# Graph network layers: edge groups of 4 tiles in place of 8, and a tile lead of 18 turns in place of 22

## The diff under test

In `fast_layer` alone, a group of edge tiles for the index load, the feature load and the message write is 4 tiles in place of 8. The ring of loaded groups has 8 places in place of 4, so it still holds 32 tiles; the two message buffers hold 4 tiles each in place of 8. A tile leads its block by 18 turns in place of 22. `GET` and `PUT` keep their values. The three groups loaded ahead of the weights are 12 tiles in place of 24.

```diff
     starts, flag, loc = tab["starts"], tab["flag"], tab["loc"]
 
-    TILE = 22
+    GT, GSLOTS = 4, 8
+    GROUPS = -(-E // (P * GT))
+    TAIL = (E - (GROUPS - 1) * P * GT) // GT
+    TILE = 18
     SUM = GB + 9
     AHEAD = 5
     GET, ADD, PUT = 40, TILE + 1, 13
```

## The program it belongs to

```python
def _layer(h, efeat, src, dst, W1, b1, W2, b2, W3, b3):
    m = (h[src] + efeat) @ W1 + b1
    score = jnp.sum(h[dst] * m, axis=-1)
    smax = jax.ops.segment_max(score, dst, num_segments=N_NODES)
    smax = jnp.where(jnp.isfinite(smax), smax, 0.0)
    w = jnp.exp(score - smax[dst])
    denom = jax.ops.segment_sum(w, dst, num_segments=N_NODES)
    wsum = jax.ops.segment_sum(w[:, None] * m, dst, num_segments=N_NODES)
    neigh = wsum / jnp.maximum(denom, 1e-30)[:, None]
    deg = jax.ops.segment_sum(jnp.ones_like(score), dst, num_segments=N_NODES)
    self_msg = jnp.where((deg == 0)[:, None], h @ W3 + b3, h @ W2 + b2)
    x = self_msg + neigh
    return jnp.where(x >= 0, x, x * NEG_SLOPE)

h = _layer(x, edge_attr, src, dst, ...layer 0...)
h = _layer(h, edge_attr, src, dst, ...layer 1...)
x = _layernorm(x + h)
x = _layernorm(x + hyperbolic_aggregation(x, edge_weight, src, dst))
```

## The kernel as it stood

| what | before |
|---|---|
| time, median of 3 runs | 3220.87 us (3218.0 to 3229.15) |
| the profiled execution's own time | 3235.66 us |
| its span | 3233.9 us |
| VectorE (DVE) busy | 2665.3 us (82%) |
| TensorE (PE) busy | 2282.0 us (71%) |
| GpSimd (POOL) busy | 2091.8 us (65%) |
| ScalarE (ACT) busy | 1274.3 us (39%) |
| load of a 512 KB group of edge features, issue to landing, median | 4.0 us |
| first DVE score of a block, layer 1 | at 127.2 us |

### One profiled run, no edit

The page is one execution under the profiler, slowest core; times in us unless marked ns, Lnnn a source line. Parts: engine busy times, 40 slices in busy tenths (PEclk is TensorE's granted clock), DMA queues, the critical chain, the costliest instruction groups (busy, mean ns, idle before and its releaser), DMA issues. The chain is left out here.

```text
span 3233.9 us, 73716 instructions
## 1 busy us (share of the span) xinstructions
PE 2282.0 (71%) x16370; PEld 1911.0 (59%) x16370; DVE 2665.3 (82%) x13178; ACT 1274.3 (39%) x5090; POOL 2091.8 (65%) x2385
## 2 busy tenths in 40 slices
PE   2699999999976999999998635455550555555552
PEld 1488888888864888888887512222220555554542
DVE  6399999999983988998997769999991587877877
ACT  0344444444423444444454203333330244454545
POOL 1888777777408888887883017777775777766600
PEclk9999999999997999999999855555555787686875
DMA  1688877878636888887886234444422778787763
GB/s 37 181 237 235 234 232 232 235 226 239 193 106 181 234 235 230 245 240 224 238 242 176 75 116 160 160 152 147 149 97 67 200 197 234 203 225 214 198 172 111
DMA packets 601935, 607.14 MB, mean 188 GB/s; under 512 B 115570, under 2 KB 544804, under 8 KB 595354
## 3 DMA queue, kind: packets, MB, share of 16 engines
q1 hardware_dynamic: 548826, 523.48, 54.2%
q0 software_dynamic: 52672, 78.97, 9.7%
HBM read 419.48 MB, written 182.65 MB: 186 GB/s over the span
## 5 line engine op out<-in xcount | busy, mean ns | idle before, releaser
L1967 PE MATMUL r_p<-r_xg,r_A 128*128 128x128 f32 x2352 | 394.6, 338 | 362.1 <-DVE r_A L1839 362.1
L1967 PEld LDWEIGHTS r_p<-r_xg,r_A 128*128 128x128 f32 x2352 | 363.8, 245 | 393.1 <-DVE r_A L1839 393.0
L1284 POOL DMA_INDIRECT q_hs<-h,q_idx x392 | 426.7, 1089 | 201.4 <-DMA q_idx<-in_src_dram 135.6
L1796 POOL DMA_INDIRECT r_xa<-xtab,r_idx x392 | 435.8, 1112 | 181.6 <-issue 120.3
L1560 PE MATMUL q_pX<-q_hb,q_onehot 128*96 128x128 f32 x3128 | 483.6, 277 | 78.3 <-DVE q_prod L1343 75.9
L598 POOL DMA_INDIRECT src_sorted<-src_recs,p_pos x392 | 400.5, 1022 | 202.6 <-issue 105.5
L1394 DVE TENSOR_SCALAR q_A<-iota_n,q_place,q_acol 96x128 f32<-96x128 f32 x1564 | 522.5, 384 | 0.0
L1284 POOL DMA_INDIRECT q_hs<-in_x_dram,q_idx x392 | 408.2, 1041 | 161.8 <-DMA q_idx<-in_src_dram 96.7
L1581 PE MATMUL q_pO<-q_m,q_A 97*128 97x128 f32 (+1 forms) x3128 | 481.4, 276 | 0.0
L1467 ACT COPY q_mt<-q_pM 128x128 f32<-128x128 f32 (+1 forms) x784 | 207.8, 265 | 687.4 <-PE q_pM L1548 682.4
L1575 PE MATMUL q_pO<-q_w,q_hT 128*128 128x256 f32 x1564 | 473.1, 384 | 2.5 <-DVE q_pre L1401 1.3
(11 more groups left out here) (273 smaller groups left out, 4771.3 us busy)
## 6 DMA issues: line engine op xcount, KB each, us to landing
q_m<-g SPq DMA_DIRECT2D x782, 96.0 KB
h<-q_o SPq DMA_DIRECT2D x194, 256.0 KB
q_eg<-in_edge_attr_dram SPq DMA_DIRECT2D x96, 512.0 KB, 4.0
g<-q_mt SPq DMA_DIRECT2D x96, 512.0 KB
r_xg<-xs SPq DMA_DIRECT2D x196, 198.0 KB
q_rows<-rows SPq DMA_DIRECT2D x196, 192.0 KB
xtab<-p_a SPq DMA_DIRECT2D x12, 2112.0 KB
xs<-r_xa SPq DMA_DIRECT2D x48, 528.0 KB
```

What stands on the lines that cost most here:

```text
L1284: pool.indirect_dma_start(out=hs[0:p, r, c, :], out_offset=None, in_=hin, in_offset=bass.IndirectOffsetOnAxis(ap=idx[0:p, r, c:c + 1], axi ...
L1796: pool.indirect_dma_start(out=xa[0:p, r, c, :], out_offset=None, in_=xtab, in_offset=bass.IndirectOffsetOnAxis(ap=idx[0:p, r, c:c + 1], ax ...
L1967: last = nc.tensor.matmul(pR[k][:, h * P:(h + 1) * P], A[:, k, j, h * P:(h + 1) * P], xg[:, k, j, 0:P], start=(j == 0), stop=(j == SJ - 1))
```

## Expected

The prediction took VectorE to bound layer 1 and TensorE layer 2, with GpSimd busiest at each layer's start. From 3221 us it took 12 for the shorter start and 4 for row waits, added 3 for transfers: 3208 us, range 3190 to 3225.

## On the chip

The edit cost 3.2% of the run time.

The kernel became slower: 3324.06 us (median of 4 runs, 3319.63 to 3335.15) against 3221.85 us for the kernel before (median of 4 runs, the three earlier ones and one more), a ratio of 1.032 with a 95% interval of 1.0288 to 1.0351. The profiled execution took 3335.15 us, its span is 3333.4 us.

What follows compares the result with a forecast made beforehand.

Steps and rivals of the forecast that it cites:

- VectorE was said to set the pace of layer 1 and TensorE that of layer 2: Steady turns: VectorE in layer 1 and TensorE in layer 2, each busy 193 of 200 us, bound; their work stays unchanged.
- Cutting the lead by four tiles: Start of each layer: four tiles fewer before the first block, 6.7 us in layer 1, about 5.5 in layer 2, together 12.
- Shorter bursts on the queue: VectorE's waits for row loads, 10.5 us in 500 of layer 1, may shrink, worth perhaps 4 us in both layers.
- The doubled group transfers and waits on SyncE and the smaller packets: SyncE and DMA engines: twice the group transfers and waits, more and smaller packets, 3 us given back.
- The strongest way to the other side: ScalarE's copy waits for a message-buffer write: up to 59 us, giving 3267 us; slower by over 0.3% had chance 0.16.

## Looking back

### Why the prediction was wrong

The forecast was 3208 us, with a range from 3190 to 3225 us; the kernel took 3324.06 us, slower and not faster than the 3221.85 us before. The main cause of the loss is SyncE's program. SyncE issues every transfer of a layer but the gathers, one after the other, most of them taking 0.32 to 0.46 us of its time, and it loads the first edge of each block into a register (0.27 us at the median, some 0.7 us on average with the register operations and gaps around it). In the kernel before it stood still (gaps of over 0.15 us between its instructions) for only 13.4 of the 500 us from 300 to 800 us. Groups of 4 add 49 load pairs (indices and features) and 49 message writes to each layer. In the kernel after a load pair takes 1.00 us of SyncE's time at the median, with the waits in front of it, and a write 0.55 us: 1.55 us more in eight turns. In the steady stretch this is what was lost: eight turns took 18.1 us against 16.7, 1.4 us more, while SyncE's standing still fell by 0.2 us in eight turns (to 6.6 of 500 us). For a whole layer 49 times 1.55 us is an estimate of 76 us, but the turns between the first and the last score grew by 54 us. Some of the added loads run before the first score, SyncE's idle time shrank, and once the group loads had ended the last 30 message reads were issued in 5.7 us less than before in layer 1 and 7.5 us less in layer 2; why these were faster is open.

Two runs show it from both sides. Two more register loads in eight turns on SyncE, with every transfer as before, slowed the kernel before from 3234.8 to 3329.9 us. With the change kept whole and only the index and feature loads of the groups issued by ScalarE the kernel took 3183.9 us against the same 3234.8. The first of the two adds no transfer, so such a loss needs neither more transfers nor smaller packets.

Step by step:

- VectorE was said to set the pace of layer 1 and TensorE that of layer 2, with no work taken from or given to either. This is the step that failed. Busy shares of 193 of 200 us were taken for a bound. From 300 to 800 us VectorE's waits came to 16.0 us before, 10.5 of them for row loads that SyncE issues. With the index and feature loads moved from SyncE to ScalarE none of these 10.5 us was left; VectorE rose to 198 of 200 us in layer 1, and TensorE to 197 in layer 2. SyncE has no column in the windows, because issuing DMAs is not counted as busy. Its timeline showed it.
- Cutting the lead by four tiles was to bring the first block 6.7 us earlier in each layer. The number was met (6.7 us in layer 1, and 6.3 us less between the two layers' scores), but partly by luck: the first score waits for two things, and the lead moves only one of them. With the lead alone cut it came 0.9 us earlier, because VectorE stood 9.09 us for a row load that SyncE issues behind the message write of the second group of 8. With the groups alone halved it came 1.1 us earlier, because VectorE then stood 5.63 us for TensorE and its tiles. Only both together moved it by 6.7 us. That this reaches the end was not shown: with groups of 4, a lead of 22 and the write issued 17 turns ahead, the scores began 5.0 us later and the kernel took the same time within the intervals (ratio 1.0302 against 1.032 to the kernel before). SyncE issued the first hundred message reads in 212.2 us there and in 215.9 us in the change, which gives most of the start back; its instructions took longer in the change (171.4 against 167.8 us in sum over that stretch), and why is open.
- Shorter bursts on the queue were to shrink VectorE's waits for the row loads, worth 4 us. These waits grew from 10.5 to 53.2 us in 500 us. The rows came late because SyncE issued them late: they also grew, to 40.8 us, when only two register loads were added to its program.
- The doubled group transfers and waits on SyncE and the smaller packets were to cost 3 us. This is the term of the sum that was mis-sized: the turns grew by some 54 us a layer, 108 us in all. The runs put it on SyncE's program: two register loads in eight turns, with no packet changed, cost 95 us, and with the loads issued by ScalarE the kernel with the same smaller packets took 3183.9 us against 3234.8.
- The strongest way to the other side was named as ScalarE's wait for a message buffer. It exists, 8.4 us in 500 us, but is not the cause; that its price of 59 us came nearer to the measured loss than the forecast did is chance. The wait was large (162.2 us in 500) only with groups of 4, a lead of 22 and the write left at 13 turns ahead, where the buffer is wanted back in the turn of its write; that kernel took 1.0498 of the time before.

The Trainium skill's page "DMA: Bandwidth & Descriptors", section "Issuing engines are not separate DMA queues", says that transfers of several issuing engines run on the same DMA engines, and that spreading them saves only the sequencer's issue time, "usually small relative to the DMA itself". The traces agree on the single transfer (0.43 us of issue against 4.2 us to landing for a feature load before). But the sum over one engine's program was the bound here, and moving two kinds of its issues was worth the difference between ratios of 1.032 and 0.9855 to the kernel before.

### What to carry to other kernels

Before a change adds transfers, add up the instructions of the engine that issues them, register loads and waits included, and compare the sum with the length of a turn: an engine without a column of busy time can be the bound. When the busiest engines stand just short of full, as VectorE and TensorE did here with 193 of 200 us, look for one that feeds them all in program order. And when a lead or a group size changes, write down for each wait which turn it now looks at: a lead cut by four turns alone cost 13%, and groups halved at the old lead cost 5% in place of 3%, by waits that had each moved by four turns.

### What the runs showed of the hardware

A load of one word from SBUF into a SyncE register took 0.27 us at the median and up to 1.30 us; with the register operations and gaps around them, four of them in four turns are some 3 us of about 8.3 us, more than any kind of transfer costs SyncE. Of the 525 transfers that SyncE issued from 300 to 800 us in the kernel before, 409 took 0.32 to 0.46 us and 16 over 1 us, up to 1.71 us. In the kernel after one store of 256 KB took 1.50 us, where the median store took 0.41 us. What makes these long was not tried.
